# Four fused convolution and attention layers on one core: a w1 block copied by ScalarE, the mask expanded after a weight cast, and one pair of products issued ahead of the averages

**Trace summary.** How to read it: one execution, slowest core, us unless ns; L and a number is a source line. 1 busy time by engine, 2 the same in 40 slices (tenths; PEclk the granted TensorE clock), 3 DMA queues, 4 the chain that set the end, 5 groups by cost and what they waited for, 6 DMA issues and landing times.

```text
span 87.8 us, 1374 instructions
## 1 busy us (share of the span) xinstructions
PE 81.7 (93%) x463; PEld 62.7 (71%) x463; DVE 64.7 (74%) x151; ACT 50.5 (58%) x97; POOL 33.9 (39%) x50
## 2 busy tenths in 40 slices
PE   6999999998999999999999999999998999998910
PEld 2334975685677888889899899999856878565700
DVE  5759993987777956996668488866799997687720
ACT  4257260895459499996976869700028554570940
POOL 5601365599307009605696825700050034010400
PEclk9999999999999999999999999999999999999999
DMA  1899100000000000000000000000000000000085
GB/s 37 296 401 378 49 0 0 0 0 0 0 4 7 0 0 0 0 0 0 11 0 0 0 0 0 0 7 0 0 0 0 0 0 0 0 4 0 14 275 189
DMA packets 2278, 3.68 MB, mean 42 GB/s; under 512 B 224, under 2 KB 1632, under 8 KB 2272
## 3 DMA queue, kind: packets, MB, share of 16 engines
q1 hardware_dynamic: 1984, 3.18, 10.2%
q10 hardware_dynamic: 288, 0.42, 1.4%
HBM read 2.55 MB, written 1.05 MB: 41 GB/s over the span
## 4 chain that ended last, share of the span: by engine, by line
PE 67%; DVE 12%; ACT 8%; DMA 5%; issue 3%; DVEq 0%; ACTq 0%
PE ps L1129 13%; PE ps L1210 10%; PE ps L1096 9%; PE ps L1111 8%; PE ps L952 5%; DMA pa<-in_pack_a 5%; PE ps L1088 4%; PE ps L1003 3%; DVE bn_st L808 2%; PE ps L1260 2%; PE ps L1016 2%; ACT z_h L500 2%; DVE z_st L710 1%; ACT z L624 1%; DVE z L891 1%
## 5 line engine op out<-in xcount | busy, mean ns | idle before, releaser
L759 DVE TENSOR_REDUCE nmx<-ps 128x1 f32<-128x1024 f32 x8 | 9.8, 1222 | 5.3 <-PE ps L1096 5.2
L545 ACT CAST et_h<-ps 128x512 fp32r<-128x512 f32 x16 | 8.6, 590 | 3.5 <-PE ps L1111 2.9
L646 DVE TENSOR_TENSOR et_l<-ps,et_h 128x512 fp32r<-128x512 f32 x16 | 10.2, 682 | 0.4 <-ACT et_h L545 0.4
L539 ACT ACTIVATE ex<-ps,nmx 128x1024 f32<-128x1024 f32 x8 | 9.1, 1133 | 0.0
L1111 PE MATMUL ps<-ident,ex 128*128 128x128 f32 x64 | 8.4, 274 | 0.0
L930 PE MATMUL ps<-const-bfloat16-1.0 128*128 128x512 bf16 x21 | 7.5, 510 | 0.8 <-PEq L1319 0.8
L1111 PEld LDWEIGHTS ps<-ident,ex 128*128 128x128 f32 x64 | 7.3, 140 | 1.0 <-issue 0.2
L426 POOL TENSOR_TENSOR v<-x_sb,z 128x512 f32<-128x512 f32 x4 | 5.1, 1286 | 5.1 <-ACT x_sb L551 5.0
L1088 PE MATMUL ps<-p_h,t_h 128*128 128x512 f32 x16 | 6.6, 415 | 0.0
L1096 PE MATMUL ps<-p_h,t_l 128*128 128x512 f32 x16 | 6.4, 399 | 0.0
L1096 PE MATMUL ps<-p_l,t_h 128*128 128x512 f32 x16 | 6.3, 394 | 0.0
(11 more groups left out here) (214 smaller groups left out, 205.0 us busy)
## 6 DMA issues: line engine op xcount, KB each, us to landing
x_sb<-in_x SPq DMA_DIRECT2D x2, 512.0 KB, 4.6
out<-z SPq DMA_DIRECT2D x4, 128.0 KB, 2.0
w2t_sb<-in_w2t SPq DMA_DIRECT2D x1, 384.0 KB, 5.7
w3t_sb<-in_w3t SPq DMA_DIRECT2D x1, 384.0 KB, 5.8
wz_in_sb<-in_wz3t SPq DMA_DIRECT2D x1, 256.0 KB, 5.9
out<-z SPq DMA_DIRECT2D x1, 256.0 KB, 2.8
out<-z ACTq DMA_DIRECT2D x1, 256.0 KB, 3.0
pb<-in_pack_b SPq DMA_DIRECT2D x1, 164.0 KB, 5.1
```

What stands on the lines that cost most here:

```text
L539: nc.scalar.activation(ex[:, i % 2, :], pair(SCORE[i]), ACT.Exp, bias=nmx[:, i:i + 1], accum_out=rsum[:, i:i + 1]).then_inc(ex_done, 1)
L545: nc.scalar.copy(et_h[:, b * HT:(b + 1) * HT, ms(i)], bank(TRANS + b).rearrange("p (j n) -> p j n", j=HT)).then_inc(eth_ready, 1)
L646: return nc.vector.tensor_tensor(dst, src, as32(high), ALU.subtract)
L759: nc.vector.tensor_reduce(nmx[:, i:i + 1], pair(SCORE[i]), axis=AX.X, op=ALU.max, negate=True).then_inc(mx_done, 1)
```

**Old kernel.**

| | before |
|---|---|
| median of 3 runs | 89.57 us (89.52 to 89.6) |
| profiled execution | 89.91 us, span 87.8 us |
| PE (TensorE matmul) busy | 81.7 us, 93% |
| PEld (TensorE weight load) busy | 62.7 us, 71% |
| DVE (VectorE) busy | 64.7 us, 74% |
| ACT (ScalarE) busy | 50.5 us, 58% |
| POOL (GpSimd) busy | 33.9 us, 39% |
| chain that ended last | PE 67%, DVE 12%, ACT 8%, DMA 5%, issue 3% |
| granted TensorE clock | 9 tenths or more in all 40 slices |

**Computes.**

```python
# layer 0: grouped convolutions under a mask
out = x * m1
out = relu(gconv1x1(out, w1)) * m2
out = relu(gconv3x3(out, w2)) * m2
z = relu(gconv1x1(out, w3) + x)
# layer 1: normalise over everything, project to 8 channels and back
xn = (z - mean(z)) * rsqrt(var(z) + EPS)
z1 = z + 0.3 * Wd.T @ (Wd @ xn)
# layer 2: attention over the 1024 positions
t, p, g = Wt @ z1, Wp @ z1, Wg @ z1          # 128 x 1024 each
y = g @ softmax(t.T @ p, axis=-1).T
x3 = batchnorm(Wz @ y) + z1
# layer 3: projections, a second-order kernel, group norm, residual
out = groupnorm(Wz3 @ rbf(Wt3 @ x3, Wp3 @ x3, Wg3 @ x3)) + x3
```

**Modification.** ScalarE copies the second of w1's two blocks, ahead of its first mask expansion. ScalarE's cast of the first block of w2 (`w2bd_h[:, 0]`) comes ahead of the full expansion of the mask (`m_full`) and no longer behind it. On TensorE, the two high products of t with z's last quarter come ahead of the averages; those of p and g stay where they were.

```diff
+            act.wait_ge(w1_zero, 1)
             act.wait_ge(pa_in, 16)
+            nc.scalar.copy(w1bd[:, :].rearrange("p (k s) -> p k s", k=KT)[MID:P, :, OC:2 * OC], w1c[MID:P]).then_inc(w1_ready, 1)
             nc.scalar.copy(m_cols[:, :].rearrange("p (c r) -> p c r", r=REP),
                            maskc.unsqueeze(2).broadcast_to([P, MC * MC, REP])).then_inc(mcols_ready, 1)
+            act.wait_ge(w2bd_ready, 2)
+            nc.scalar.copy(w2bd_h[:, 0], w2bd[:, 0]).then_inc(w2bdh_ready, 1)
             act.wait_ge(mcols_ready, 1)
             nc.scalar.copy(m_full[:, :].rearrange("p (a r c) -> p a r c", a=MC, r=REP // 2),
                            m_cols[:, :].rearrange("p (a c) -> p a c", a=MC).unsqueeze(2).broadcast_to([P, MC, REP // 2, SIDE])
                            ).then_inc(mask_ready, 1)
-            for b, blocks in enumerate((2, 3)):
-                act.wait_ge(w2bd_ready, blocks)
-                nc.scalar.copy(w2bd_h[:, b], w2bd[:, b]).then_inc(w2bdh_ready, 1)
+            act.wait_ge(w2bd_ready, 3)
+            nc.scalar.copy(w2bd_h[:, 1], w2bd[:, 1]).then_inc(w2bdh_ready, 1)
...
-            w1v = w1bd[:, :].rearrange("p (k s) -> p k s", k=KT)
             dve.wait_ge(w1_zero, 1)
             dve.wait_ge(pa_in, 16)
-            nc.vector.tensor_copy(w1v[0:MID, :, 0:OC], w1c[0:MID]).then_inc(w1_ready, 1)
-            nc.vector.tensor_copy(w1v[MID:P, :, OC:2 * OC], w1c[MID:P]).then_inc(w1_ready, 1)
+            nc.vector.tensor_copy(w1bd[:, :].rearrange("p (k s) -> p k s", k=KT)[0:MID, :, 0:OC], w1c[0:MID]).then_inc(w1_ready, 1)
...
                 project_high(G2, GCOL, i)
+            project_high(T2, TCOL, Z_ORDER[3])
 
             pe.wait_ge(const_ready, N_CONST)
             pe.wait_ge(e_ready, 1)
             pe.wait_ge(zq_done, 1)
             mm(ps[:, ZAVG_BANK, 0:2], mean_w[:, :], z_mv[:, 0:2], start=True, stop=True)
...
-            for b, cols in ((T2, TCOL), (P2, PCOL), (G2, GCOL)):
+            for b, cols in ((P2, PCOL), (G2, GCOL)):
                 project_high(b, cols, Z_ORDER[3])
```

**Predicted.** The prediction took the chain of waits as the bound, with both changes on it. Two terms of -0.2 us each sum to -0.4 us from 89.57 us: 89.17 us, stated as 89.2 us, range 88.95 to 89.5 us.

**Outcome.** New time over old: 0.9936, so faster.

The changed kernel takes 89.52 us (median of 22 runs), the kernel before 89.6 us beside it (22 runs). The medians of all runs lie close because single runs scatter by over a microsecond; the comparison that leaves out runs far above the fastest of their kernel gives a ratio of 0.9936, 95% interval 0.9907 to 0.9965, but the six runs of the changed kernel that it leaves out (89.76 to 90.17 us) have spans of 86.9 to 87.3 us like the others. The ratio stands for 0.57 us less (0.0064 x 89.6), with an interval of 0.31 to 0.83 us. The means of all 22 runs are 89.38 and 89.81 us, which is 0.43 us less. The forecast 89.2 us stood for 0.4 us less.

What follows compares the result with a forecast made beforehand.

Steps and rivals of the forecast that it cites:

- both terms: Start of the kernel: -0.2 us; TensorE's products of t moved ahead of the averages: -0.2 us.
- The start lies on the chain: From pack_a's landing, waits run through VectorE's w1 copies, w2's expansion, ScalarE's cast and VectorE's low part to conv1's masking.
- the first term: At the start, taking the second w1 copy from VectorE removes 0.18 us and a gap: -0.2 us.
- The mask behind the cast costs nothing: On ScalarE at the start, mask ready at about 7.3 us for masking at 7.4 us; cost nothing, at most 0.1 us.
- The averages would come 0.05 to 0.1 us later: On TensorE, two products of t, 0.46 us, fill a hole of 0.41 us, delaying the averages 0.05 to 0.1 us.
- y1s would become the limit, and part of the 0.4 us would be kept: At the y1s product, TensorE arrives about 0.4 us earlier but y1s limits it; about half is kept, -0.2 us.
- Everything behind follows in order: Behind the y1s product everything follows in order, so the gain was expected to last to the end.

**Why the direction and the range were right, and both terms too small.**

The change makes the kernel faster by 0.57 us (ratio 0.9936, interval 0.9907 to 0.9965); the means of all runs are 0.43 us apart, the median spans 0.5 us. The main cause is the start: with the changes at the start alone the end of the chain came 0.45 us earlier, with TensorE's moved products alone 0.31 us, with both 0.67 us, all counted from VectorE's first w1 copy in one profiled execution each. The forecast gave 0.2 us to each and 0.4 us in all. The measured 0.57 us, taken from its 89.57 us, gives 89.0 us, inside its range of 88.95 to 89.5 us; the plain median of 89.52 us, beside 89.6 us for the kernel before, lies just above it.

**The start lies on the chain, and its gain lasts: right where conv1 comes in time.** With the start alone, the first masking of conv1's result came 0.41 us earlier, ScalarE's square for the averages 0.42 us and the last output pieces 0.45 us. But the masking also needs conv1's products, which stand behind TensorE's warm-up matmuls. In the profiled execution of the changed kernel with p's products moved ahead too, the warm-up matmuls took 4.85 us and conv1's first twelve products 1.61 us, VectorE waited 0.41 us for them, and the masking came 2.32 us after the first w1 copy, against 2.35 us before: nearly the whole gain was gone. In the profiled executions a mean granted clock of 1.000 went with warm-up matmuls of 4.85 us, and a lower one with shorter warm-ups. With the start alone, the seven executions below 1.000 had a median span of 87.0 us (87.4 us before), the five at 1.000 had 87.5 us (87.5 us before). The changed kernel had 86.8 us and 87.0 us. The forecast did not name this second path.

**The size of the first term: the step that was off.** The forecast priced taking the second w1 copy from VectorE at the copy's 0.18 us and a gap, 0.2 us. Measured was 0.41 us, from two parts:

- From the start of VectorE's first w1 copy to the start of w2's expansion it was 0.41 us with the second copy between them and 0.10 us without. So taking out a copy shown as 0.18 us freed 0.31 us. The forecast took the row's busy time; the distance between the starts of the neighbours was the price. The first copy writes the partitions from 0 on, as the expansion does, and the second those from 64 on. From the first copy to the second it was 0.20 us, from the second to the expansion 0.21 us, and only from the first straight to the expansion 0.10 us. No run changed the partitions alone, so whether they are the reason is not shown.
- VectorE's low part (w2's value less its high part) took 0.74 us before and 0.56 us after, which brings the masking another 0.08 us forward (0.66 us from its start before, 0.58 after). In the kernel before, GpSimd's copy of a 128x256 weight tile (wdt) started at 6.90 us, 0.07 us ahead of VectorE's operation; in the changed kernel VectorE was first (6.56 against 6.82 us). With only GpSimd's copy held back, the low part of the otherwise unchanged kernel took 0.56 us too, and the next VectorE operation that the copy then met took 0.75 us instead of 0.55. The forecast had no such term. The Trainium skill says in SBUF — State Buffer, Who interferes with whom, that a VectorE instruction with two SBUF inputs contends with a GpSimd instruction that reads SBUF, and that issue order decides who blocks. The trace agrees with both: when VectorE was first, GpSimd's copy took 0.55 us and not 0.40. The same section of the Trainium skill calls the shared port pair an exclusive lock. The trace does not bear out a full block: beside an overlap of 0.33 us (6.97 to 7.30 us, by a record of GpSimd whose ends are rough) the low part grew by 0.18 us.

**The mask behind the cast costs nothing: right.** It was ready at 6.97 us for a masking at 7.14 us. What the forecast did not see is that the two changes at the start need each other. With the w1 copy alone on ScalarE, VectorE waited 0.62 us for the cast instead of 0.18, and the masking stood at 2.35 us from the first w1 copy, as before. With the mask alone behind the cast, the cast still waited for VectorE's expansion and started 1.07 us after the first w1 copy, as before. In the kernel before, the full mask ended at 6.26 us and the expansion at 6.33 us. The cast had to wait for both, for the expansion as its input and for the mask as the work ahead of it on ScalarE, and they ended together. So shortening one alone gave nothing, and the two together gave the whole 0.4 us.

**The averages would come 0.05 to 0.1 us later: wrong, they came no later.** From ScalarE's square to the copy of the averages it was 0.96 us before, in the changed kernel and with the products alone. The forecast compared the slot behind two more products (21.01 us) with the start of the averages (20.96 us). But in the kernel before, TensorE stood idle and paid for its restart: the chain gives the first pair of averages 0.14 us of issue and 0.35 us, against 0.12 us in the changed kernel, where their weights load behind running products.

**y1s would become the limit, and part of the 0.4 us would be kept: right.** The weight load of the y1s product waited 0.35 us in both kernels with the moved products. The kept part was about 0.3 us and not 0.2 us, of which 0.05 us is the delay of the averages that did not come: from the square to the cast of p it was 5.65 us before, 5.37 us after and 5.35 us with the products alone. With p's two products moved ahead as well, that stretch grew to 5.83 us and the wait to 0.82 us. So t's products just fill the hole, and any more is paid in full, because the y1 chain then sets the time. The timed ratio of that last kernel (0.9938, 0.989 to 0.9987) does not show this loss. Its spans do: in the executions with a mean granted clock below 1.000, where conv1 comes in time, the median is 87.25 us (four executions), against 86.8 us with t's products alone, 0.45 us more. What its shorter time outside the span (1.8 us against 2.4 us) comes from stays open.

**Everything behind follows in order: right.** In the changed kernel the cast of p and the last output pieces are both 0.75 us earlier on the clock of the traces, of which 0.08 us is the earlier start of VectorE's first w1 copy in that execution.

**What to carry to other kernels.**

When an operation starts within a few hundredths of a microsecond of the end of two things it waits for, an input and the work ahead of it on its engine, price a change to one of them at zero and look for the change that shortens both. Price the removal of a small operation by the distance between the starts of its neighbours, not by its busy time. Before counting a gain, look how far behind the next path is (here conv1 behind the warm-up matmuls), since it can take the gain in some executions and not in others. A hole in front of a wait can be filled with work that stands behind it, for free up to its length; read the length with the restart of the pipe in it, and stop there, since the next product delays whatever the wait was feeding.

**What the runs showed of the hardware.**

- Beside a GpSimd copy that had started first, VectorE's subtraction of two SBUF tiles (128x384) took 0.73 to 0.75 us where the copy led by 0.06 or 0.07 us, 0.63 us where it led by 0.17 us, and 0.56 us alone. A second such subtraction took 0.75 us where the copy (0.54 us long) had started 0.20 us before it, beside another VectorE operation. GpSimd's copy (128x256) took 0.40 us when first and 0.54 to 0.59 us when second.
- The eleven warm-up matmuls at the start took between 3.98 and 4.85 us in executions of nearly the same code. They start 0.43 us apart, which is 1.2 GHz for their 512 columns, TensorE's lower level, though the granted clock reads 1.00 there; in the shorter executions the last ones ran faster. Where they took 4.85 us, conv1 started at 5.61 to 5.71 us instead of 5.33 to 5.48, and in two of these four executions it held the first masking back. The Trainium skill says in TensorE: Matmul & The Clock Gate, What you observe, that the transition to the higher level varies from run to run; the runs agree.
- In the eight profiled executions, a mean granted clock of 1.000 went with warm-up matmuls of 4.85 us, and one of 0.993 to 0.997 with shorter ones (3.98 to 4.32 us). The missing part is not a slower kernel: it lies in the last 3 us of the span, where TensorE had no matmul left (0.60 from 86 us on in the changed kernel, 1.00 in the kernel before). The 11 executions of the changed kernel at 1.000 had a median span of 87.0 us, the 11 others 86.8 us.
